# Two mixture stages of an eight-stage network: who splits the weights, and how tokens travel there and back

**Trace summary.** How to read it: one execution, slowest core, us unless ns; L and a number is a source line. 1 busy time by engine, 2 the same in 40 slices (tenths; PEclk the granted TensorE clock), 3 DMA queues, 4 the chain that set the end, 5 groups by cost and what they waited for, 6 DMA issues and landing times.

```text
span 3481.8 us, 39014 instructions
## 1 busy us (share of the span) xinstructions
PE 2568.8 (74%) x13950; PEld 2044.1 (59%) x13954; DVE 1618.8 (46%) x2425; ACT 1036.5 (30%) x1542; POOL 965.9 (28%) x606
## 2 busy tenths in 40 slices
PE   5786788846624367867999999998675899566664
PEld 3665688834312246656888888887343444466664
DVE  3323688843373543234554555545433553443333
ACT  2322344422223433321222222222322355222221
POOL 4111588832202141123110111100421100054443
PEclk8997799968856678977999999999787798677876
DMA  2001355520010000001000001000000000133333
GB/s 90 0 0 38 138 181 180 177 73 0 3 73 0 0 0 0 0 0 49 25 12 12 24 24 44 0 0 0 0 0 8 1 2 3 42 119 113 116 120 123
DMA packets 47894, 156.02 MB, mean 45 GB/s; under 512 B 9379, under 2 KB 26544, under 8 KB 35889
## 3 DMA queue, kind: packets, MB, share of 16 engines
q0 software_dynamic: 22080, 104.89, 8.8%
q1 hardware_dynamic: 25712, 49.77, 4.2%
HBM read 139.68 MB, written 18.35 MB: 45 GB/s over the span
## 4 chain that ended last, share of the span: by engine, by line
PE 52%; DVE 21%; POOL 8%; issue 8%; DMA 6%; ACT 4%; SPq 1%; DVEq 1%; POOLq 0%; ACTq 0%
PE PS L523 10%; PE PS L509 10%; PE PS L1227 4%; PE PS L1217 4%; DMA Wff<-in_L_w,L3f_wi 3%; DVE L0f_hh L975 3%; PE PS L1162 2%; DVE small L1339 2%; PE PS L1178 2%; PE PS L784 2%; PE PS L767 2%; PE PS L1886 2%; PE PS L1191 2%; DMA Wraw<-in_L_w,L3f_wi 2%; POOL L3f_back L1028 2%
## 5 line engine op out<-in xcount | busy, mean ns | idle before, releaser
L564 ACT ACTIVATE L2f_h<-PS,cols 128x512 f32<-128x512 f32 x256 | 175.8, 690 | 568.1 <-PE PS L509 568.0
L523 PE MATMUL PS<-L2f_w2h,L2f_hh 128*128 128x256 f32 x1024 | 295.7, 289 | 47.2 <-DVE L2f_hl L598 47.2
L523 PE MATMUL PS<-L2f_w2h,L2f_hl 128*128 128x256 f32 x1024 | 293.6, 287 | 0.0
L523 PE MATMUL PS<-L2f_w2l,L2f_hh 128*128 128x256 f32 x1024 | 293.4, 286 | 0.0
L596 DVE CAST L2f_hh<-L2f_h 128x512 fp32r<-128x512 f32 x256 | 125.0, 488 | 297.9 <-ACT L2f_h L564 295.9
L523 PEld LDWEIGHTS PS<-L2f_w2h,L2f_hh 128*128 128x128 f32 x1024 | 198.5, 194 | 62.8 <-issue 40.1
L598 DVE TENSOR_TENSOR L2f_hl<-L2f_h,L2f_hh 128x512 fp32r<-128x512 f32 x256 | 228.2, 891 | 8.8
L509 PE MATMUL PS<-xh,L2f_w1h 128*128 x512 | 207.8, 406 | 1.2 <-DVE X L578 1.2
L509 PE MATMUL PS<-xl,L2f_w1h 128*128 x512 | 206.2, 403 | 0.0
L509 PE MATMUL PS<-xh,L2f_w1l 128*128 x512 | 204.7, 400 | 0.0
L523 PEld LDWEIGHTS PS<-L2f_w2l,L2f_hh 128*128 128x128 f32 x1024 | 199.4, 195 | 7.9
(11 more groups left out here) (495 smaller groups left out, 6870.1 us busy)
## 6 DMA issues: line engine op xcount, KB each, us to landing
Wff<-in_L_w SPq DMA_DIRECT2D x18, 1024.0 KB, 4.9
Wraw<-in_L_wkv SPq DMA_DIRECT2D x2, 2048.0 KB, 7.8
L0f_z<-L0f_back SPq DMA_DIRECT2D x8, 512.0 KB, 7.4
L3f_z<-L3f_back SPq DMA_DIRECT2D x8, 512.0 KB, 7.5
X<-in_x SPq DMA_DIRECT2D x1, 2048.0 KB, 10.2
Wraw<-in_L_wq SPq DMA_DIRECT2D x2, 1024.0 KB, 9.8
Wraw<-in_L_wo SPq DMA_DIRECT2D x2, 1024.0 KB, 11.9
L0f_rows<-L0f_XN SPq DMA_DIRECT2D x4, 512.0 KB, 4.1
```

The lines of the kernel that those rows point to most:

```text
L523: mm = pe.matmul(out, st.hT[hi][:, fc % RING, i * P:(i + 1) * P], st.w2[u][wi][:, fc, :], start=(fc == 0 and i % 2 == 0 and k == 0), stop= ...
L564: act.activation(st.h32[:, fc % RING, :], PS[:, fc % RING, :], ACT.Gelu, bias=bias)\
```

**Timings so far.**

| what | us |
|---|---|
| median of 3 runs | 3475.21 (3475.13 to 3477.76) |
| the profiled execution's own time | 3483.62 |
| its span | 3481.8 |
| PE busy | 2568.8 (74%) |
| DVE busy | 1618.8 (46%) |
| ACT busy | 1036.5 (30%) |
| POOL busy | 965.9 (28%) |
| DVE CAST L0f_hh, 92 of them, mean of one | 1.302 |
| DVE CAST L2f_hh (same shape, another stage), 256 of them, mean of one | 0.488 |
| groups of L0f in the span | 412 to about 712 |
| groups of L3f in the span | 3053 to about 3440 |

**Task.**

```python
# L0f: F = 1024, input layernorm(x)
probs = softmax(x @ gate_w); topw, topi = top_k(probs, 2); topw = topw / topw.sum(-1)
for each expert: acc = acc + cw * (gelu(x @ w1_i) @ w2_i)
# L3f: F = 512, input rmsnorm(x) * ln2_w
g = silu(h @ w1.T) * (h @ w3.T)
out = out + (g @ w2[e].T) * wfull[:, e:e+1]
```

**Modification.**

- GpSimd no longer subtracts: the remainder of `w2` is made by VectorE (`weights(g, 1)`), and GpSimd only issues DMAs.
- The rounded hidden value is written by ScalarE: in L0f by a second Gelu from PSUM, in L3f by a copy. VectorE only makes the remainder.
- Five staging buffers in place of three.
- The slot lists' one-hot arrays are bf16; one of them is made by ScalarE.
- A token's two weights travel as two more columns of its row (`ROW` = 258), stored by a small DMA.
- x is stored to DRAM (`sums`), the results are added to it there by accumulating indirect DMAs, each of which waits for the one before, and x is read back at the end.

```diff
         LAGS = 2
-        RAW = (Wff[:, 0:2048], Wff[:, 2048:4096], Wraw[:, 3072:5120])
-        ROUTE_GAP, ROUTE_CHOSEN, ROUTE_STEPS = 8, 13, 44
+        RAW = (Wff[:, 0:2048], Wff[:, 2048:4096], Wraw[:, 2048:4096], Wraw[:, 4096:6144], Wraw[:, 6144:8192])
+        ROUTE_GAP, ROUTE_CHOSEN, ROUTE_WEIGHED, ROUTE_MASKED, ROUTE_STEPS = 8, 13, 16, 38, 43
...
-            st.rows = nc.dram_tensor(f"{name}_rows", (B * S, D), F32).ap()
-            st.back = nc.dram_tensor(f"{name}_back", (2 * B * S, D), F32).ap()
+            st.rows = nc.dram_tensor(f"{name}_rows", (B * S, ROW), F32).ap()
+            st.sums = nc.dram_tensor(f"{name}_sums", (B * S + P, D), F32).ap()
             low = Arena(nc, XH_AT)
-            st.XN = low(f"{name}_XN", [P, T, D], F32)
-            st.xs = [low(f"{name}_xs{u}", [P, SUB, D], F32) for u in range(2)]
+            st.XN = low(f"{name}_XN", [P, T, ROW], F32)
+            st.xs = [low(f"{name}_xs{u}", [P, SUB, ROW], F32) for u in range(2)]
...
-            st.at_lo = early(f"{name}_atlo", [P, 2 * T, P], F32)
+            st.at_lo = early(f"{name}_atlo", [P, 2 * T, P], BF16)
+            st.at_hi = early(f"{name}_athi", [P, 2 * T, 2, NS], BF16)
             assert early.at <= at + 4 * DC * f1 * 4
-            st.at_hi = Wraw[:, 3072:3072 + 2 * T * 2 * NS].rearrange("p (a f s) -> p a f s", a=2 * T, f=2)
...
+            sp.wait_ge(*sg.at("router_steps", ROUTE_WEIGHED))
+            sp.dma_start(st.rows.rearrange("(t p) c -> p t c", p=P)[:, :, D:ROW], st.XN[:, :, D:ROW]).then_inc(sg("c_stored"), 16)
+            for b in range(B):
+                if st.src is not X:
+                    sp.wait_ge(*sg.at("own_added", b + 1))
+                sp.dma_start(st.sums[b * S:(b + 1) * S, :].rearrange("(t p) c -> p t c", p=P), X[:, b * BT:(b + 1) * BT, :])\
+                    .then_inc(sg("x_stored"), 16)
+            sp.dma_start(st.sums[B * S:B * S + P, :], X[:, 0, :]).then_inc(sg("x_stored"), 16)
...
-            sp.wait_ge(*sg.at("y_sent0", 16 * SUB * ((NG + 1) // 2)))
-            sp.wait_ge(*sg.at("y_sent1", 16 * SUB * (NG // 2)))
+            sp.wait_ge(*sg.at("y_sent", 16 * SUB * NG))
             for b in range(B):
-                for k in range(2):
-                    at = (k * B + b) * S
-                    sp.dma_start(st.z[k][:, b * BT:(b + 1) * BT, :], st.back[at:at + S, :].rearrange("(t p) c -> p t c", p=P))\
-                        .then_inc(sg(f"z_loaded{b // 2}"), 16)
+                sp.dma_start(X[:, b * BT:(b + 1) * BT, :], st.sums[b * S:(b + 1) * S, :].rearrange("(t p) c -> p t c", p=P))\
+                    .then_inc(sg(f"x_loaded{b}"), 16)
...
+            act.wait_ge(*sg.at("router_steps", ROUTE_MASKED))
+            act.activation(st.at_hi[:, :, 1, :], st.mask[:, :, :], ACT.Copy, scale=const("part1")).then_inc(sg("rexp"), 1)
...
+                        if n >= 4:
+                            act.wait_ge(*sg.at("g2_done", n - 3))
+                        act.wait_ge(*sg.at("act_done", n + 1))
+                        act.activation(st.hT[0][:, n % 4, :], st.h32[:, n % 2, :], ACT.Copy).then_inc(sg("hi_done"), 1)
                     else:
                         if n >= 2:
                             act.wait_ge(*sg.at("lo_done", n - 1))
-                        act.activation(st.h32[:, n % 2, :], PS[:, n % 4, :], ACT.Gelu).then_inc(sg("act_done"), 1)
+                        act.activation(st.h32[:, n % 2, :], PS[:, n % 4, :], ACT.Gelu)
+                        if n >= 4:
+                            act.wait_ge(*sg.at("g2_done", n - 3))
+                        act.activation(st.hT[0][:, n % 4, :], PS[:, n % 4, :], ACT.Gelu).then_inc(sg("act_done"), 1)
...
-            go(dve.tensor_tensor(hi[:, :, 1, :], const("tile")[:, None, :].to_broadcast(over), phi[:, :, None].to_broadcast(over), ALU.is_equal))
-            go(dve.tensor_tensor(hi[:, :, 0, :], hi[:, :, 1, :], const("dest")[:, :, None].to_broadcast(over), ALU.mult))
-            go(dve.tensor_tensor(hi[:, :, 1, :], hi[:, :, 1, :], cc[:, :, None].to_broadcast(over), ALU.mult))
+            go(dve.tensor_tensor(st.mask[:, :, :], const("tile")[:, None, :].to_broadcast(over), phi[:, :, None].to_broadcast(over), ALU.is_equal))
+            assert go.n == ROUTE_MASKED, go.n
+            dve.tensor_tensor(st.at_hi[:, :, 0, :], st.mask[:, :, :], const("dest")[:, :, None].to_broadcast(over), ALU.mult)\
+                .then_inc(sg("spread"), 1)
...
-            def weights(g):
-                raw, _ = raw_part(st, g, 0)
-                hi, lo = (x[:, :, :].rearrange("p a b -> p (a b)") for x in st.w1[g % 2])
-                dve.wait_ge(*sg.at("w1_hi", g + 1))
-                dve.tensor_tensor(lo, raw, hi.bitcast(F32), ALU.subtract).then_inc(sg("w1_lo"), 1)
+            def weights(g, k):
+                raw, _ = raw_part(st, g, k)
+                hi, lo = (x[:, :, :].rearrange("p a b -> p (a b)") for x in (st.w1, st.w2)[k][g % 2])
+                dve.wait_ge(*sg.at(("w1_hi", "w2_hi")[k], g + 1))
+                dve.tensor_tensor(lo, raw, hi.bitcast(F32), ALU.subtract).then_inc(sg(("w1_lo", "w2_lo")[k]), 1)
 
             def tokens(g):
                 dve.wait_ge(*sg.at("xt_hi", g + 1))
+                i = g * SUB
+                dve.tensor_tensor(st.cs[:, i:i + SUB], st.kth[:, i:i + SUB], st.xs[g % 2][:, :, D + 1], ALU.mult).then_inc(sg("xs_read"), 1)
+                dve.wait_ge(*sg.at("xs_read", 2 * g + 1))
+                dve.tensor_tensor(st.cs[:, i:i + SUB], st.cs[:, i:i + SUB], st.xs[g % 2][:, :, D], ALU.add).then_inc(sg("xs_read"), 1)
                 hi, lo = st.xT[g % 2]
                 dve.tensor_tensor(lo[:, :, :], PS[:, 6 + g % 2, :].rearrange("p (c q) -> p c q", c=DC), hi[:, :, :].bitcast(F32), ALU.subtract)\
                     .then_inc(sg("xt_lo"), 1)
 
-            weights(0)
+            weights(0, 0)
             tokens(0)
+            weights(0, 1)
...
-                dve.wait_ge(*sg.at("act_done", n + 1))
-                if n >= 4:
-                    dve.wait_ge(*sg.at("g2_done", n - 3))
-                dve.tensor_copy(st.hT[0][:, n % 4, :], st.h32[:, n % 2, :]).then_inc(sg("hi_done"), 1)
-                dve.wait_ge(*sg.at("hi_done", n + 1))
+                dve.wait_ge(*(sg.at("hi_done", n + 1) if sw else sg.at("act_done", n + 1)))
                 dve.tensor_tensor(st.hT[1][:, n % 4, :], st.h32[:, n % 2, :], st.hT[0][:, n % 4, :].bitcast(F32), ALU.subtract)\
                     .then_inc(sg("lo_done"), 1)
                 if j == 0 and g + 1 < NG:
-                    weights(g + 1)
+                    weights(g + 1, 0)
                 if j == min(1, nu - 1) and g + 1 < NG:
                     tokens(g + 1)
-            if st.src is not X:
-                dve.wait_ge(*sg.at("own_added", B))
+                if j == min(2, nu - 1) and g + 1 < NG:
+                    weights(g + 1, 1)
             for b in range(B):
-                blk = slice(b * BT, (b + 1) * BT)
-                if b % 2 == 0:
-                    dve.wait_ge(*sg.at(f"z_loaded{b // 2}", 64))
-                dve.tensor_tensor(st.z[0][:, blk, :], st.z[0][:, blk, :], st.z[1][:, blk, :], ALU.add).then_inc(sg("z_added"), 1)
-                dve.wait_ge(*sg.at("z_added", b + 1))
-                dve.tensor_tensor(X[:, blk, :], st.z[0][:, blk, :], X[:, blk, :], ALU.add).then_inc(sg("x_done"), BT)
+                dve.wait_ge(*sg.at(f"x_loaded{b}", 16))
+                dve.sem_inc(sg("x_done"), BT)
...
-                if h >= 3:
-                    pool.wait_ge(*(sg.at("w1_lo", (h - 3) // 2 + 1) if h % 2 else sg.at("w2_lo", (h - 3) // 2 + 1)))
+                if h >= 5:
+                    pool.wait_ge(*(sg.at("w1_lo", (h - 5) // 2 + 1) if h % 2 else sg.at("w2_lo", (h - 5) // 2 + 1)))
                 pool.indirect_dma_start(out=raw, out_offset=None, in_=(st.W1, st.W2)[k],
                                         in_offset=bass.IndirectOffsetOnAxis(ap=st.wi[:, g:g + 1], axis=0)).then_inc(loaded[0], 16)
 
             def gather(g):
                 if g >= 2:
-                    pool.wait_ge(*sg.at("xt_full", g - 1))
+                    pool.wait_ge(*sg.at("xs_read", 2 * (g - 1)))
                 for s in range(SUB):
                     i = g * SUB + s
                     pool.indirect_dma_start(out=st.xs[g % 2][:, s, :], out_offset=None, in_=st.rows,
                                             in_offset=bass.IndirectOffsetOnAxis(ap=st.of[:, i:i + 1], axis=0)).then_inc(sg(f"xs_loaded{g % 2}"), 16)
 
-            def scatter(g):
-                pool.wait_ge(*sg.at("y_read", g + 1))
-                for s in range(SUB):
-                    i = g * SUB + s
-                    pool.indirect_dma_start(out=st.back, out_offset=bass.IndirectOffsetOnAxis(ap=st.to[:, i:i + 1], axis=0),
-                                            in_=st.y[:, g % 2, s, :], in_offset=None, bounds_check=2 * B * S - 1, oob_is_err=False)\
-                        .then_inc(sg(f"y_sent{g % 2}"), 16)
-
-            def split(g):
```

(125 more changed lines are left out.)

**Effect.** Slower: a run takes 0.63% more time than it did.

The changed kernel takes 3497.24 us (median of 4 runs, 3495.64 to 3500.21) against 3475.17 before: a ratio of 1.0063, 95% interval 1.0045 to 1.0080. It is slower by 22 us where 133 us less were forecast.

The account below looks back on a forecast made before the run. It took TensorE to bound the first mixture and a loop through the weights the last; 39 + 60 + 24 + 10 = 133 us off 3475 gave 3342 us, with 3295 to 3400 holding it 8 times in 10.

Parts of the forecast that it names:

- The first mixture goes from 14.07 to 12.4 us a group, as TensorE becomes the limit: L0f groups: VectorE left with about 9 us of work, TensorE limiting at 12.4 us; 1.7 us off each of 23, 39 us.
- The reading of the long copies: First mixture: the 5.16 us copy of `hh` once a group comes from VectorE and GpSimd conflicting while GpSimd subtracts `w2`.
- The last mixture's loop through the weights gets 2.6 us shorter a group: L3f's load, round, store `y`, scatter, subtract, load loop, 18.8 us before, shrinks by about 2.6 us a group, 60 us.
- The forecast's own terms, 2.4 and 2 off and 2.2 on: L3f loop: 2.40 us subtraction gone, load from 8 to 6 us, two gather issues between the scatters adding about 2.2 us.
- The slot lists give 12 us in each mixture: Slot-list products in each mixture: 64 become 32 in bf16 with one fewer VectorE pass, about 12 us each, 24 in all.
- The way back gives 5 us at each end: Ends of both mixtures: half the reading, no additions, but last two scatters in sequence; 5 us each, 10 in all.
- The way to a slower time was scatters that take 8 us to land: Serial accumulating scatters landing in 8 us: groups about 18 and 20.5 us, whole about 3590; chance of slower 0.05.

**Why the prediction was wrong.**

The forecast was 3342 us, and 3497 was measured. The main cause is the order in which GpSimd issues. Before, a group's gather of tokens was issued ahead of the scatter of an earlier group's results; the change puts it behind the first scatter, which waits for `y`. With that one call moved back ahead, the changed kernel took 3404 us, 93 us less; and with the same swap made in the kernel before, which has none of the rest, that kernel took 73 us more. The second cause is the accumulating way back. With plain scatters put back alone the kernel took 3481 us, 16 less; put back with the order mended, they gave another 86, and the kernel took 3318 us.

**The first mixture goes from 14.07 to 12.4 us a group, as TensorE becomes the limit (39 us).** Half right. The reading of the long copies holds: in the kernel before, the copy that ran from 541.39 to 546.54 us lay over this subtraction (timeline of GpSimd):

```profile
541.63 4.61 POOL L1036 TENSOR_TENSOR L0f_w2l<-Wraw,L0f_w2h 128x2048 fp32r<-128x2048 f32 x1
```

The copy itself went to ScalarE, but the subtraction for the remainder of `hh`, which stayed on VectorE and took up to 5.57 us, took 0.69 at most in the changed kernel. But TensorE did not become the limit: the loop through gather and `y` held a group at 13.7 us and more, and the stretch gave 2 us. In that loop the first gather's issue takes 2.8 us in place of 0.95, as VectorE now subtracts `w2` at that moment. Only with the order and the way back both mended was TensorE busy without a gap, at 11.9 us a group, and then the stretch gave 55 us.

**The last mixture's loop through the weights gets 2.6 us shorter a group (60 us).** This is the step that failed. It took the loop of the kernel before and edited its terms: the subtraction out, gathers and a wait in. It counted the gathers as 2.2 us that delay the *second scatter*, and did not ask what the gathers themselves now wait for. That closes another loop: `y`, scatter (2.81 us), the first gather's issue (1.13), the second one's landing (4.08), turning (1.11), products (2.56, 3.47 and 1.44), rounding (1.90), `y`. It takes 20.7 us in one group against 18.8 of the old one, and the stretch grew by 32 us. The old loop did shrink: with the gather first it shows at 16.2 us, which is the forecast's 18.8 less 2.6. It was just no longer the longest in the changed kernel. That the two agree is partly luck. The load did fall, from 8.15 to 5.96 us, but the wait for the first scatter's landing, which had no price in the forecast, made the two scatters take 7.0 us in place of 3.0, and the gathers were not in that loop. The forecast's own terms, 2.4 and 2 off and 2.2 on, leave 2.2 us a group and not 2.6, before that wait; 2.2 would be 51 us in place of 60.

The loop is tight because of the order in which three engines have their instructions in the program. GpSimd stood at the scatter that waits for `y` for 175 of 350 us in the last mixture, with the gather behind it; TensorE has the turning ahead of the products that lead to `y`; ScalarE writes `y` behind the rounding. So a late gather stops the work that would release it.

**The slot lists give 12 us in each mixture (24 us).** Right in size: 12.8 and 9.9 us to the first `y`, 22.7 together. The products fell from 14.0 to 3.2 us. From the statistics to the last of them it is 11.7 us less in the first mixture and 14.7 in the last, where 4.8 us are lost again between there and the first `y`.

**The way back gives 5 us at each end (10 us).** Half right: 3.7 us gained in the first mixture, 3.2 lost in the last. The single read-back of x is shorter, but the last scatters land one after the other at 3.7 to 3.9 us each. With the plain way back put back alone, both signs turn round: 3.7 us more in the first mixture and 3.1 less in the last.

**The way to a slower time was scatters that take 8 us to land.** It named the wrong carrier. They land in 4.0 us (median, 3.2 to 7.0 in the last mixture) against 2.9 for plain ones in the kernel before, and the kernel is slower all the same. The worry itself was not idle: with the gather first the accumulating scatters take 6.6 us (median, up to 9.4) in the first mixture and 4.9 in the last, against 3.9 and 2.8 for plain ones in the same order, and GpSimd waits 145 us for them in the two together.

No run here left the waits between accumulating scatters out. The Trainium skill, page "DMA: Bandwidth & Descriptors", section "Two DMAs through the same engine are not ordered", says that a later DMA may read what an earlier one has not yet written, and that only a wait on the earlier one's semaphore orders them. The two runs that had no such waits wrote each pair's result to its own row instead, and that is worth 86 us once the order is mended.

Not settled: stages whose code did not change took 9.5 us longer in the profiled run. In the five traces that can be compared with it, the stretch between the two mixtures ranges from 2233 to 2240 us against 2242, so part of that may be chance. Whether the rounded copy that ScalarE now makes in the last mixture costs anything was not tried; it stands in the chain there once both causes are mended, 0.64 us a group.

TensorE's clock hardly bears on the 22 us: over the groups of the last mixture the granted clock was 0.77 before and 0.76 after.

**What to carry to other kernels.**

When calls are reordered in a queue that runs in order, follow what each of them now stands behind, not only the terms of the old critical loop: the next loop may be one that the profile before doesn't show. Issue what feeds the next group ahead of anything that waits for the last one's result. A change of many parts that comes out level may hide one such pair: here moving one call ahead of another was worth 93 us.

**What the hardware showed that was not expected.**

- An accumulating scatter costs GpSimd more as well: 1.6 us of issue (median) against 1.0 for a plain one of the same size, and 4.0 against 2.9 us to land. The plain one starts later behind `y`, though (0.8 us against 0.3), so ahead of a gather the two cost about the same.
- Issues by GpSimd are stretched by VectorE. In the changed kernel's L3f the first scatter takes 2.81 us; it starts at 3378.59, while VectorE subtracts two SBUF operands from 3377.62 to 3379.91, and the second, with VectorE idle, takes 1.61 (timelines of VectorE, then of GpSimd):

```profile
3377.62 2.29 DVE L973 TENSOR_TENSOR L3f_w1l<-Wraw,L3f_w1h 128x2048 fp32r<-128x2048 f32 x1 [1.11 <-ACT L3f_w1h L824]
...
3378.59 2.81 POOL L1044 DMA_INDIRECT L3f_sums<-L3f_y,L3f_to  x1 [10.61 <-ACT L3f_y L841]
...
3384.39 1.61 POOL L1044 DMA_INDIRECT L3f_sums<-L3f_y,L3f_to  x1 [0.30 <-issue]
```

  It is not that the first of the two is always slower: in L0f, at 481.56, the first takes 1.60 with VectorE idle, and the gather behind it 2.80 while VectorE subtracts from 483.11 to 485.40. So leaving only DMAs on GpSimd did not end their conflict. The Trainium skill, "GPSIMD Engine Reference", section "1. Specifications", names contention of the two for SBUF when a VectorE instruction has two SBUF inputs; the trace agrees.
- A stall can cost twice. After TensorE's 9.3 us wait for the rows, 12 products took 2.56 us in place of 1.44: the granted clock is 0.50 from 3387.3 to 3391 us, which is 1.2 GHz, and 1.00 again from 3392.5. The granted clock over groups of L3f was 0.76 in the changed kernel (3100 to 3450 us) and 0.87 in the one with the gather first and the plain way back (3030 to 3280).
